# Windowed attention: the bias of q and k added by GpSimd as a rotated table instead of by a matmul

**Trace summary.** The page is one execution under the profiler, slowest core; times in us unless marked ns, Lnnn a source line. Parts: engine busy times, 40 slices in busy tenths (PEclk is TensorE's granted clock), DMA queues, the critical chain, the costliest instruction groups (busy, mean ns, idle before and its releaser), DMA issues. The chain is left out here.

```text
span 1341.9 us, 31863 instructions
## 1 busy us (share of the span) xinstructions
PE 1102.1 (82%) x10770; PEld 951.1 (71%) x10770; DVE 892.2 (66%) x2232; ACT 666.7 (50%) x1627; POOL 498.8 (37%) x778
## 2 busy tenths in 40 slices
PE   1699999999985999999999289999920018999996
PEld 0577777777764999999999167787710017887886
DVE  5467777777773565656665568888869866456542
ACT  2456666666653666665656434444426204455432
POOL 1356666666663111111111033343309323343321
PEclk9999999999997999999999589999965557999898
DMA  2200000000000000000000001111034200111000
GB/s 75 62 25 27 26 24 23 23 23 24 28 3 1 0 0 0 0 0 0 0 0 1 5 16 38 40 49 47 31 103 156 95 24 24 40 51 36 31 24 24
DMA packets 43029, 40.27 MB, mean 30 GB/s; under 512 B 4882, under 2 KB 40024, under 8 KB 42968
## 3 DMA queue, kind: packets, MB, share of 16 engines
q1 hardware_dynamic: 39896, 31.08, 7.1%
q0 software_dynamic: 3072, 8.39, 2.0%
HBM read 18.45 MB, written 20.98 MB: 29 GB/s over the span
## 5 line engine op out<-in xcount | busy, mean ns | idle before, releaser
L457 DVE TENSOR_TENSOR hid_hl<-hid,hid_hl 128x256 fp32r<-128x256 f32 (+1 forms) x231 | 122.6, 555 | 95.2 <-ACT hid_hl L512 95.2
L528 ACT ACTIVATE hid<-bank,enc_b 128x256 f32<-128x256 f32 (+1 forms) x231 | 107.9, 467 | 80.9 <-PE bank L78 80.5
L496 POOL TENSOR_TENSOR h<-h,bias_wide 128x512 f32 (+2 forms) x33 | 42.2, 1279 | 265.0 <-DVE xn L444 265.0
L325 ACT ACTIVATE V<-bank 64x128 f32<-64x128 f32 x256 | 69.4, 271 | 132.0 <-PE bank L199 117.7
L76 PE MATMUL bank<-xn_t,enc_w 128*128 128x256 f32 (+1 forms) x462 | 130.4, 282 | 1.6 <-DVE xn_t L451 1.6
L78 PE MATMUL bank<-xn_t,enc_w 128*128 128x256 f32 (+1 forms) x462 | 130.3, 282 | 0.0
L77 PE MATMUL bank<-xn_t,enc_w 128*128 128x256 f32 (+1 forms) x462 | 130.2, 282 | 0.0
L283 POOL TENSOR_TENSOR V<-V,sinv 128x512 f32<-128x512 f32 x64 | 66.6, 1041 | 107.8 <-DVE sinv L235 107.8
L76 PE MATMUL bank<-wqkv_hl,xt_hl 128*128 128x512 f32 (+1 forms) x256 | 95.1, 371 | 4.3 <-POOL xt_hl L272 2.7
L288 POOL TENSOR_TENSOR V<-V 128x512 f32<-128x512 f32 x64 | 81.4, 1272 | 26.2 <-DVE V L244 26.2
L512 ACT ACTIVATE hid_hl<-hid 128x256 fp32r<-128x256 f32 (+1 forms) x231 | 90.4, 406 | 0.0
(11 more groups left out here) (326 smaller groups left out, 3517.7 us busy)
## 6 DMA issues: line engine op xcount, KB each, us to landing
V<-in_x_t SPq DMA_DIRECT2D x64, 128.0 KB, 2.2
rows<-h SPq DMA_DIRECT2D x16, 512.0 KB
out<-h SPq DMA_DIRECT2D x16, 512.0 KB
ffn_w<-in_ffn_w SPq DMA_DIRECT2D x2, 1024.0 KB, 8.7
V<-in_enc_w SPq DMA_DIRECT2D x1, 896.0 KB, 4.8
V<-in_qkv_w SPq DMA_DIRECT2D x1, 768.0 KB, 5.0
f_h<-rows,idx POOLq DMA_INDIRECT x32, 2.8
out<-f_res,idx POOLq DMA_INDIRECT x32, 2.4
```

What stands on the lines that cost most here:

```text
L325: t = nc.scalar.activation(v_half[c * WTOK:(c + 1) * WTOK, j, w, :], ps_v[w * WTOK:(w + 1) * WTOK, c * P:(c + 1) * P], ACT.Copy)
L457: nc.vector.tensor_tensor(hid_hl[:, LO, c % SPLIT, 0:n], hid[:, c % BUF, 0:n], high(hid_hl[:, HI, c % SPLIT, 0:n]), ALU.subtract).then_inc ...
L496: nc.gpsimd.tensor_tensor(rest, rest, wide[:, W_OUT, :].unsqueeze(1).to_broadcast([P, m, DIM]), ALU.add)
L528: nc.scalar.activation(hid[:, c % BUF, 0:n], ring[c % RING][:, 0:n], ACT.Gelu, bias=b1[:, c:c + 1]).then_inc(gelu_done, 1)
```

**Starting point.**

| what | value |
|---|---|
| time, median of 3 runs | 1347.35 us (1342.3 to 1348.73) |
| the profiled execution's own time | 1343.74 us |
| its span | 1341.9 us |
| mean granted TensorE clock | 0.914 of full speed |
| busy, whole span: PE, DVE, ACT, POOL | 1102.1, 892.2, 666.7, 498.8 us |
| busy, 200 to 300 us: PE, DVE, ACT, POOL | 99.00, 77.96, 60.91, 66.92 us |

**Computes.**

```python
qkv = xw @ qkv_w.T + qkv_b
qkv = qkv.reshape(-1, N, 3, NH, hd).transpose(2, 0, 3, 1, 4)
q, k, v = (qkv[0], qkv[1], qkv[2])
q = _rope2(q.reshape(-1, WH, WW, hd)).reshape(-1, NH, N, hd)
k = _rope2(k.reshape(-1, WH, WW, hd)).reshape(-1, NH, N, hd)
attn = jax.nn.softmax(q * scale @ jnp.swapaxes(k, -2, -1), axis=-1)
out = (attn @ v)...
return out @ proj_w.T + proj_b
# _rope_axis, on each half of a head:
r1 = x1 * cos - x2 * sin
r2 = x1 * sin + x2 * cos
```

**Change tried.** The matmul against ones goes. The prologue builds a table of 128 x 512 float32, the bias of q and k rotated by each token's angles, from a broadcast load of the bias, and GpSimd adds it to the first product of the rotation before it adds the second. Three small transfers that spread the bias rows for the matmul go too.

```diff
@@ tokenizer, TensorE
                         for k in range(KC):
-                            product(nc, ps_qk[:, :], parts(lambda c: xt_hl[:, j % 2, c, k, :]),
-                                    parts(lambda c: wqkv_hl[:, c, k, 0:2 * DIM]), k == 0, False)
-                        nc.tensor.matmul(ps_qk[:, :], ones_r[:, :], bias_qk[:, :], start=False, stop=True).then_inc(qk_ready, 1)
+                            t = product(nc, ps_qk[:, :], parts(lambda c: xt_hl[:, j % 2, c, k, :]),
+                                    parts(lambda c: wqkv_hl[:, c, k, 0:2 * DIM]), k == 0, k == KC - 1)
+                        t.then_inc(qk_ready, 1)
@@ tokenizer, GpSimd
                     if live(s, 0):
                         pool.wait_ge(rope_done, s + 1)
                         after(pool, tq_ready, s)
+                        nc.gpsimd.tensor_tensor(rope_c, rope_c, rope_bias[:, :], ALU.add).then_inc(rope_shifted, 1)
+                        pool.wait_ge(rope_shifted, s + 1)
                         nc.gpsimd.tensor_tensor(qk_rot, rope_c, rope_s, ALU.add).then_inc(rope_added, 1)
@@ prologue, transfers
+                sp.dma_start(wide_qk, a["bias"][0:2].rearrange("(o r) n -> o (r n)", o=1).to_broadcast([P, 2 * DIM])).then_inc(loaded, 16)
...
                 for e in range(3):
                     sp.dma_start(bias3[e:e + 1], exact[:, e, :]).then_inc(bias_sent, 16)
-                    sp.dma_start(rows[e:e + 1, B_QK:B_QK + 2 * DIM], exact[0:2, e, :]).then_inc(bias_sent, 16)
                     sp.dma_start(rows[e:e + 1, B_FFN:B_FFN + DIM], exact[6:7, e, :]).then_inc(bias_sent, 16)
@@ prologue, VectorE
-                dve.wait_ge(bias_sent, 9 * 16)
-                V.tensor_copy(g["bias_qk"][:, :], rows[:, B_QK:B_QK + 2 * DIM])
+                dve.wait_ge(bias_sent, 6 * 16)
+                heads = lambda ap: ap.rearrange("p (a n) -> p a n", n=HD)
+                bias, table, swapped = heads(wide_qk), heads(g["rope_bias"][:, :]), heads(swap_qk)
+                V.tensor_tensor(table, bias, const[:, C_COS:C_COS + HD].unsqueeze(1).to_broadcast([P, 2 * HEADS, HD]), ALU.mult)
+                for e in range(2):
+                    n = V.tensor_tensor(swapped[:, :, e::2], bias[:, :, 1 - e::2],
+                                        const[:, C_SIN + e:C_SIN + HD:2].unsqueeze(1).to_broadcast([P, 2 * HEADS, HD // 2]), ALU.mult)
+                done(n)
+                V.tensor_tensor(g["rope_bias"][:, :], g["rope_bias"][:, :], swap_qk, ALU.add)
```

More of the change, by code:

```diff
@@ L110, in tokenizer @@
         p_ready, pt_copied, out_copied = sem("p_ready"), sem("pt_copied"), sem("out_copied")
-        h_copied, h_shifted = sem("h_copied"), sem("h_shifted")
+        h_copied, h_shifted, rope_shifted = sem("h_copied"), sem("h_shifted"), sem("rope_shifted")
         ps_qk, ps_vh, ps_tq, ps_pt = g["bank"][0:4]
@@ L121, in tokenizer @@
         sin = const[:, C_SIN:C_SIN + HD]
-        ones_r, bias_qk, wide_proj = g["ones_r"], g["bias_qk"], g["wide_proj"]
+        rope_bias, wide_proj = g["rope_bias"], g["wide_proj"]
         LAST, PROJ, SHIFT, STAT = NPAIR, 7, 8, 9
@@ L603 @@
 NBIAS = 7 * DIM
-NROWS = 3
-B_QK, B_FFN = 0, 2 * DIM
+NROWS = 1
+B_FFN = 0
 W_V, W_OUT = 0, 1
@@ L625, in prologue @@
         ph, turns = (g["th"][:, free + i * TPB * PLANES:free + (i + 1) * TPB * PLANES] for i in range(2))
+        wide_qk, swap_qk = g["early"](1, 2 * DIM)[:, 0], g["early"](1, 2 * DIM)[:, 0]
         posn = sb("pos_n", [P, TPB])
@@ L664, in _ @@
                 pe.wait_ge(shifts_ready, 3)
-                pe.wait_ge(loaded, 32)
+                pe.wait_ge(loaded, 48)
                 pe.wait_ge(w_loaded, 32)
@@ L671, in _ @@
                 m.then_inc(shift_ready, 1)
-                pe.wait_ge(bias_sent, 9 * 16)
+                pe.wait_ge(bias_sent, 6 * 16)
                 nc.tensor.matmul(ps_wide[0][:, 0:2 * DIM], ones3[:, :], bias3[:, PROJ_B * DIM:(PROJ_B + 2) * DIM], start=True, stop=True)
@@ L725, in _ @@
                 V.tensor_copy(shifts_v[:, :, PROJ_B], bv[:, :]).then_inc(shifts_ready, 1)
-                dve.wait_ge(loaded, 32)
+                dve.wait_ge(loaded, 48)
                 dve.wait_ge(shift_ready, 1)
@@ L1709, in early @@
                 at[0] += n * m
+                assert at[0] <= NT * DIM
                 return g["V"][:, at[0] - n * m:at[0]].rearrange("p (k n) -> p k n", n=m)
@@ L1716, in program @@
                     g["wqkv_hl"] = first.enter_context(nc.sbuf_tensor("wqkv_hl", [P, 2, KC, 3 * DIM], F32R))
-                    g["bias_qk"] = first.enter_context(nc.sbuf_tensor("bias_qk", [P, 2 * DIM], F32R))
+                    g["rope_bias"] = first.enter_context(nc.sbuf_tensor("rope_bias", [P, 2 * DIM], F32))
                     g["wide_proj"] = first.enter_context(nc.sbuf_tensor("wide_proj", [P, DIM], F32))
```

**Effect.** Slower: a run takes 5.7% more time than it did.

| what | before | after |
|---|---|---|
| time, median of 4 runs | 1346.53 us | 1422.04 us (1420.54 to 1425.53) |
| the profiled execution's own time | 1343.74 us | 1425.53 us |
| its span | 1341.9 us | 1423.4 us |
| mean granted TensorE clock | 0.914 | 0.894 |
| busy, whole span: PE, DVE, ACT, POOL | 1102.1, 892.2, 666.7, 498.8 us | 1113.9, 890.5, 669.0, 568.0 us |

The ratio of the times is 1.0568, with a 95% interval of 1.0535 to 1.0601: 75.5 us slower by the medians. The profiled execution of the kernel after is the slowest of its four, and that of the kernel before lies 2.8 us under its median, so the spans overstate the difference (81.5 us).

A forecast was written before the change was run, and what follows sets the result against it. The prediction took one closed loop through four engines, including GpSimd's addition, to bound the attention stage. Net 1.30 us times 64 steps (+83 us) and about -1 us in the prologue gave +82 us: 1429 us, between 1416 and 1442 us.

The forecast's parts named there:

- next to nothing came back for the matmul: Attention step: without matmul L178 the rotation starts at most some 0.04 us sooner, since reciprocal L235 ends where it begins.
- the leg from GpSimd's split of the next x to the projection: Attention loop: GpSimd's x split (L272), behind addition L288, releases the next projection (L76); a step takes 5.49 us.
- GpSimd's idle time might absorb the addition: Rival, held unlikely: 1.6 us idle per step before L283 absorbs the addition, 0.23 us returns 64 times; about 1333 us.
- The price of the addition: GpSimd's new addition in the attention loop, priced at 1.27 us per step by L288, which has the same shape.
- The term for the semaphore: Attention step: the wait on GpSimd's own semaphore, estimated at 0.07 us from gaps between a writer and its reader.
- The prologue: Before the steps: three transfers of 0.62 us issue each go, against one load and about 2 us VectorE work; about -1 us.
- The lower clock: TensorE: more idling could lower its granted clock, a heavier miss toward slower; no size given.
- The sum: Whole kernel: net 1.30 us times 64 steps is +83 us, prologue about -1 us, together +82 us.

**Why the prediction was right, and which terms were mis-sized.**

**The main cause.** The kernel became slower by 75.5 us (1346.53 to 1422.04 us) since GpSimd's new addition of 128 x 512 elements stands between VectorE's rotation and everything that waits for the rotated q and k, on a closed loop that sets the step. The loop runs from GpSimd's last addition to TensorE's transposes, to ScalarE's copy and exponential, to VectorE's sum, reciprocal and rotation, and back to GpSimd. The addition takes 1.09 us, and 0.08 us pass from its end to the start of the next addition. The step grew from 5.49 to 6.65 us where the clock is full, and 63 such differences of 1.16 us are 73 us. With the addition taken away, and the matmul still gone, the kernel took 1339.5 us beside 1341.8 us of the one before. With an addition of the same size moved into GpSimd's idle time it took 1342.2 us, at more GpSimd work. With the addition made twice it took 1506.3 us, and the step at full clock grew by another 1.17 us. So the place of the addition makes the loss, not the amount of work. With TensorE's idle time filled by matmuls of no use the granted clock was 1.00 over 200 to 300 us and the kernel still took 1415.6 us, so a lower clock is a small part of it.

**That next to nothing came back for the matmul: right.** The prediction gave its removal at most 0.04 us a step, since the rotation starts as the reciprocal ends, ahead of it in VectorE's queue. In the kernel without matmul and without addition the ordinary step is 5.49 to 5.50 us, as before. Its 63 steps together are 2.6 us shorter, which is 0.04 us for each, but that is luck: the gain lies in the first six steps and a few longer ones. The prediction spelled out the leg from GpSimd's split of the next x to the projection; the leg that ends last is the one through the transposes and ScalarE. In the kernel after, the product of q and k is ready 0.38 us before the rotation starts. As the addition stands ahead of both legs, the price is the same.

**That GpSimd's idle time might absorb the addition: rightly held unlikely.** GpSimd idled 1.5 us in each step ahead of the product with the reciprocal, more than the addition takes. It stayed idle (101.5 us before, 101.8 us after), since the addition can start only when the rotation is done, which comes later. The idle time was real and could take work, as the addition moved into it shows, which left 0.25 us of it, but only work that doesn't wait for the rotation.

**The price of the addition: mis-sized.** "I price it by L288, which has the same shape and takes 1.27 us" failed as a size: the new addition took 1.09 us. Over 64 steps that is 11.5 us too much. The term for the semaphore was 0.07 us and measured 0.08 us.

In the Trainium skill, GPSIMD Engine Reference, section Elementwise, the two-input operation is given at about 2.6 cycles for an element at 1.2 GHz; an estimate from that is 1.11 us for 512 elements. The trace agrees for the new addition (1.09 us) and not for the old one of the same shape (1.27 us), so here the measurement decides.

**The prologue: mis-sized.** The prediction had 1 us of gain, from three transfers fewer against one load more; the tokenizer started 4.6 us sooner. Three transfers fewer gave 2.0 us. The other 2.6 us are read from the traces as a collision that went away: before, a copy of two columns on VectorE took 3.28 us, as GpSimd's long subtraction of 128 x 1536 elements had started 0.16 us ahead of it. In the kernel after, the subtraction began 1.9 us later and the copy was through in 0.17 us. The bias load is the only transfer added ahead of the weights that the subtraction needs, so it is the likely reason for the delay; no run took this apart. All six profiles of kernels with the new prologue show the short copy. The building of the table cost nothing, as predicted: from VectorE's first work on the last bias transfer to the first x split 4.8 us pass in both kernels.

The Trainium skill, SBUF — State Buffer, section Who interferes with whom, says that a copy in a two-port mode and a GpSimd instruction exclude each other for the whole instruction, whichever comes first. The trace agrees: the copy ended at 15.31 us, with GpSimd's subtraction (15.29 us). That the copy was in such a mode is not seen in the trace.

**The lower clock: rightly feared, and small.** In the kernel after TensorE idles 0.5 to 2.0 us ahead of the transposes of a step, mostly 1.2 to 1.4 us, and its granted clock over 200 to 300 us was 0.97 instead of 1.00: in some steps it ran partly at 1.2 GHz, and they took 7.4 to 7.6 us. With four matmuls that only fill the gap the clock was 1.00 and the 63 steps took 6.2 us less. The prediction named this as a risk and left it out of the sum.

**The sum.** Predicted were 82 us more: 1.30 us net for each of 64 steps, less 1 us in the prologue. Less 11.5 us for the addition and 3.6 us for the prologue, and with 2.6 us for the 0.04 us that the ordinary step did not give back, 0.6 us for the semaphore and 4.7 us for the longer steps, it is 75 us, where the medians differ by 75.5 us. That the forecast came so near is in part luck: two terms made it 15.1 us too dear, and others that were too small or missing took 7.9 us of that back. The second sum closes better than it should, too, for in the profiled execution some 8 us more lie behind the steps. Four of them are in the end of the tokenizer, where the kernel without the addition also loses 3.3 us; the other four are in code that both kernels share and that took 917.3 to 922.2 us from one profile to the next.

**What to carry to other kernels.**

Before work is moved from one engine to another, follow the loop of one step through all engines: an engine that is busy for two thirds of the step can be on it, and then each operation put on that loop, between a producer and its consumers, costs its whole length. Idle time can take in only work whose inputs are there before it begins; ahead of a wait on the same loop it moves along with the loop. A matmul that ends no later than something else its consumer needs gives nothing back when it goes.

**What the runs showed of the hardware that was not expected.**

- GpSimd's float32 additions of one shape, 128 x 512 with two full inputs, took different times by what they read. Adding the table to rope_c took 1.09 us in the mean, writing in place or to another tile; adding rope_s took 1.27 to 1.28 us, in place or not; adding the constants to the table took 1.30 us. The output isn't the reason; what is was not settled.
- TensorE idled 1.2 to 1.4 us ahead of the transposes in most steps of 6.65 us, and its granted clock over 200 to 300 us was 0.97. In the kernel with two additions this idle time was mostly 2.4 to 2.6 us in steps of 7.82 us, and the granted clock 0.90. With four matmuls in the gap it was 1.00.
- A copy of 128 x 2 elements on VectorE took 3.28 us beside a running GpSimd subtraction and ended with it, and 0.17 us without it.
